# Levels four and five of a triangular inverse on two 64x64 array quarters, per-head masking passes, and a new order of ScalarE's work

**Trace summary.** How to read it: one execution, slowest core, us unless ns; L and a number is a source line. 1 busy time by engine, 2 the same in 40 slices (tenths; PEclk the granted TensorE clock), 3 DMA queues, 4 the chain that set the end, 5 groups by cost and what they waited for, 6 DMA issues and landing times. The chain is left out here.

```text
span 4465.5 us, 75494 instructions
## 1 busy us (share of the span) xinstructions
PE 3443.2 (77%) x22612; PEld 2720.3 (61%) x22612; DVE 2813.7 (63%) x5624; ACT 1830.4 (41%) x5603; POOL 1666.8 (37%) x1427
## 2 busy tenths in 40 slices
PE   3599999999999999999994953988434437439885
PEld 1388878887888888888884632765322225317663
DVE  5478877787878787788875546322079965464220
ACT  2355555555555556555552430322132232302221
POOL 0134333433334333343331000788614411006887
PEclk9799999999999999999997865888766659658887
DMA  1322223222222223222222012233400000122333
GB/s 48 85 68 68 63 66 76 68 64 64 68 73 69 64 63 77 66 68 63 71 66 55 5 41 83 40 41 41 69 3 0 0 6 0 39 85 36 40 41 36
DMA packets 512744, 231.98 MB, mean 52 GB/s; under 512 B 217857, under 2 KB 488193, under 8 KB 512386
## 3 DMA queue, kind: packets, MB, share of 16 engines
q1 hardware_dynamic: 467042, 193.79, 16.9%
q0 software_dynamic: 45056, 33.59, 5.8%
q10 hardware_dynamic: 288, 0.13, 0.0%
HBM read 149.57 MB, written 77.86 MB: 51 GB/s over the span
## 5 line engine op out<-in xcount | busy, mean ns | idle before, releaser
L866 POOL TENSOR_TENSOR gd_delta_d<-gd_decay_b,gd_end_decay 128x512 f32<-128x512 f32 x128 | 187.2, 1483 | 684.9 <-DVE gd_decay_b L984 684.9
L623 PE MATMUL gd_W<-gd_w_all,gd_ht 128*128 128x512 f32 x768 | 372.0, 608 | 25.5 <-POOL gd_ht L854 19.5
L861 POOL COPY gd_end_decay<-gd_decay 128x4 f32<-128x4 f32 x128 | 45.8, 358 | 713.3 <-DVE gd_beta_k L939 713.3
L611 PEld LDWEIGHTS gd_Y<-gd_inv,gd_neg_lt 128*128 128x128 f32 x2048 | 242.5, 193 | 85.5 <-DMA gd_inv<-inv_dram 72.3
L611 PE MATMUL gd_Y<-gd_inv,gd_neg_lt 128*128 128x128 f32 x2048 | 260.1, 281 | 35.2 <-DMA gd_inv<-inv_dram 33.8
L911 DVE COPY_PREDICATED gd_inv_t<-gd_mask_t,gd_Z 128x256 f32<-128x256 int32 x256 | 110.2, 431 | 276.8 <-PE gd_Z L614 274.7
L614 PE MATMUL gd_Z<-gd_inv_t,gd_y_s 128*128 128x64 f32 x2048 | 247.0, 274 | 2.5 <-DMA gd_inv_t<-inv_dram 1.6
L614 PEld LDWEIGHTS gd_Z<-gd_inv_t,gd_y_s 128*128 128x128 f32 x2048 | 240.3, 193 | 5.5 <-issue 3.1
L770 ACT ACTIVATE gd_q_s<-gd_W 128x512 f32<-128x512 f32 x128 | 76.3, 597 | 391.2 <-PE gd_W L623 391.2
L927 DVE TENSOR_TENSOR_SCAN gd_decay<-gd_alpha,gd_four_ident 128x512 f32<-128x512 f32 x128 | 227.4, 1815 | 0.5 <-DMA gd_alpha<-alpha_dram 0.4
L1445 POOL DMA_INDIRECT out_x<-moe2x_made,moe2x_token x128 | 211.3, 1650 | 41.3 <-issue 37.5
(11 more groups left out here) (436 smaller groups left out, 9690.5 us busy)
## 6 DMA issues: line engine op xcount, KB each, us to landing
gd_alpha<-alpha_dram SPq DMA_DIRECT2D x64, 512.0 KB, 3.7
neg_dram<-gd_neg_lt SPq DMA_DIRECT2D x128, 256.0 KB, 2.4
gd_inv<-inv_dram SPq DMA_DIRECT2D x64, 512.0 KB, 4.3
gd_inv_t<-inv_dram SPq DMA_DIRECT2D x64, 512.0 KB, 5.5
inv_dram<-gd_base_w SPq DMA_DIRECT2D x128, 64.0 KB, 2.6
moe_rows<-nm_stage SPq DMA_DIRECT2D x32, 256.0 KB, 2.3
gd_base_a<-neg_dram SPq DMA_DIRECT2D x64, 64.0 KB, 2.8
moe_acc<-m_X SPq DMA_DIRECT2D x1, 4096.0 KB
```

The lines of the kernel that those rows point to most:

```text
L611: return lambda out, h: nc.tensor.matmul(out, lhsT[:, h, :], rhs_[:, h, :], start=True, stop=True)
L623: nc.tensor.matmul(bank[bank_of(name, g)][:, :], ht[:, :], w_all[:, n, g * 512:(g + 1) * 512], start=True, stop=True).then_inc(filled[bank ...
L866: tt(delta_d[g][:, :, :], delta[g][:, :, :], bc(end_decay[c % 2][:, g, :], P), ALU.mult).then_inc(made["delta_decayed"], 1)
```

**Starting point.**

| what | value |
| --- | --- |
| time, median of 3 runs (lowest to highest) | 4464.26 us (4460.53 to 4465.44) |
| the profiled execution: its time, its span | 4467.24 us, 4465.5 us |
| TensorE matmul busy over the span | 3443.2 us (77%) |
| VectorE busy | 2813.7 us (63%) |
| ScalarE busy | 1830.4 us (41%) |
| GpSimd busy | 1666.8 us (37%) |

**Task.**

```python
def step(Sst, inp):                      # over the 512 tokens, for 16 sequences and 8 heads
    q_t, k_t, v_t, a_t, b_t = inp
    Sst = Sst * a_t[..., None, None]
    kv = jnp.einsum('bhd,bhde->bhe', k_t, Sst)
    delta = (v_t - kv) * b_t[..., None]
    Sst = Sst + jnp.einsum('bhd,bhe->bhde', k_t, delta)
    o_t = jnp.einsum('bhd,bhde->bhe', q_t, Sst) * scale
    return (Sst, o_t)
...
o = rms_norm(o) * o_norm_w * jax.nn.silu(gate)
return o.reshape(b, s, H * DV) @ Wo
```

**Patch.** Levels 4 and 5 of the merge use only the two diagonal 64x64 corners of a head's matrix: each product of 128x128 becomes two products on tiles of the array at (0, 0) and (64, 64), in turn, with 32 moving columns each. Results, copies and masks shrink to match. The masking of the keys' products and the forming of the right-hand side, which were separate passes over four heads (one on GpSimd, two on VectorE), become one VectorE instruction per head; signs move so that the right-hand side is made negative. Scaling what the queries read from the state, and the last scaling of the output, go from VectorE to ScalarE, one instruction per head. TensorE's and ScalarE's orders are rearranged; ScalarE takes the roots before level 4, and TensorE's level 4 comes after the keys' products.

```diff
+        order = [("q", AHEAD, "W01"), ("E", PREV, "W23"), ("v", AHEAD, "Y01"), ("PD", PREV, "Z01"), ("dS", PREV, "W01"),
+                 ("k", AHEAD, "Y01"), ("KS", CUR, "W23"), ("k_t", AHEAD, "W01"), ("KK", AHEAD, "Y01"), ("Y4", LEVEL, "Z01"),
+                 ("QS", CUR, "W01"), ("Z4", LEVEL, "Z01"), ("z", AHEAD, "W23"), ("q_t", AHEAD, "Y01"), ("Y5", LEVEL, "Z01"),
+                 ("KQ", AHEAD, "W23"), ("o_t", PREV, "Y01"), ("Z5", LEVEL, "Z01"), ("out", PREV, "Y01"), ("Y6", LEVEL, "W01"),
+                 ("Z6", LEVEL, "W23")]
...
+        CORNERS = (slice(0, HALF), slice(HALF, P))
...
# TensorE, Y of levels 4 and 5 (Z likewise, from y_s and inv_t)
-                            last = mm(neg_lt[c % 2][g], inv[g])(out, h)
+                        for at in CORNERS:
+                            last = nc.tensor.matmul(place_of(f"Y{l}", g)[at, h * 32:(h + 1) * 32], neg_lt[c % 2][g][at, h, at],
+                                                    half(inv[g][at, h:h + 1, at], l, LOW)[:, 0, :, :],
+                                                    start=True, stop=True, tile_position=(at.start, at.start))
...
# ScalarE
+                def by_decay(use, dest, g):
...
+                    for h in range(HG):
+                        last = nc.scalar.activation(dest[g][:, h, :], place_of(use, g)[:, h * P:(h + 1) * P], ACT.Copy,
+                                                    scale=T.g[:, bass.ds(b * TPB + c, 1), g * HG + h].rearrange("p a -> p a"))
...
+                def norm_o(g):
...
+                    for h in range(HG):
+                        last = nc.scalar.activation(o_now[:, h, :], o_now[:, h, :], ACT.Copy, scale=o_unit[:, g, h:h + 1])
...
                 copy_out("q", ahead, q_s, ACT.Silu)
-                copy_out("v", ahead, v_s[other], ACT.Silu)
...
+                copy_out("v", ahead, v_s[other], ACT.Silu)
                 for g in range(NG):
...
                         squares(o[prev[1] % 2][g], sq_o, o_sum[:, g, :]).then_inc(made["o_sums"], 1)
-                level(5)
+                if prev:
+                    for g in range(NG):
+                        wait_full(act, "dS", g, *prev)
+                for g in range(NG):
+                    copy_out("k", ahead, k_s[other], ACT.Silu, g)
+                    key_squares(g)
+                copy_out("k_t", ahead, k_t)
...
+                level(4)
+                if prev:
                     for g in range(NG):
-                        wait_made(act, "o_gated", *prev, g)
+                        norm_o(g)
                 copy_out("z", ahead, z_s[other], ACT.Silu)
                 copy_out("q_t", ahead, q_t)
+                level(5)
+                by_decay("QS", o[par], 0)
...
                 copy_out("o_t", prev, o_t)
+                by_decay("QS", o[par], 1)
                 level(6)
# GpSimd
-                    tt(decay_b[g][:, :, :], decay[g][:, :, :], bc(minus_beta_k[:, g, :], P), ALU.mult).then_inc(made["decay_beta"], 1)
...
# VectorE
+                for h in range(HG):
+                    last = nc.vector.scalar_tensor_tensor(neg_lt[c % 2][g][:, h, :], view("KK", g)[:, h, :], minus_beta_k[c % 2][:, g, h:h + 1],
+                                                          decay[g][:, h, :], ALU.mult, ALU.mult)
...
-                tt(o_now, o_now, bc(o_unit[:, g, :], P), ALU.mult).then_inc(made["o_normed"], 1)
...
                 both(delta_out, PREV, "E")
-                both(scan, AHEAD)
+                if ahead:
+                    scan(0, *ahead)
                 both(o_whole, PREV, "PD")
                 both(state_next, PREV, "dS")
-                level(4)
+                both(o_variance, PREV)
+                if ahead:
+                    scan(1, *ahead)
+                both(minus_rhs, CUR, "KS")
                 if ahead:
                     key_scale(*ahead)
...
                 both(mask_keys, AHEAD, "KK")
...
+                level(4, 0)
+                level(4, 1)
                 if ahead:
                     base_inverse(*ahead, 0)
+                level(5, 0)
+                level(5, 1)
                 both(mask_queries, AHEAD, "KQ")
-                level(6)
+                add_out()
+                level(6, 0)
+                level(6, 1)
                 if ahead:
                     base_inverse(*ahead, 1)
-                add_out()
```

More of the change, by code:

```diff
@@ L402, in gdn_main @@
         o_norm = s.sb("o_norm", [P, 1])
-        mask_t = s.sb("mask_t", [P, LEVELS - 1 - FIRST, P], I32)
+        mask_t = s.sb("mask_t", [P, 1, P], I32)
         four_ident = s.sb("four_ident", [P, HG, P])
@@ L409, in gdn_main @@
         group = lambda name: [s.sb(f"{name}{g}", [P, HG, P]) for g in range(NG)]
-        (q_s, q_t, k_t, decay, decay_b, y_s, state, rhs, delta_d, o_t) = (group(n) for n in (
-            "q_s", "q_t", "k_t", "decay", "decay_b", "y_s", "state", "rhs", "delta_d", "o_t"))
+        (q_s, q_t, k_t, decay, delta, y_s, state, rhs, delta_d, o_t) = (group(n) for n in (
+            "q_s", "q_t", "k_t", "decay", "delta", "y_s", "state", "rhs", "delta_d", "o_t"))
         whole = lambda name: s.sb(name, [P, NG, HG, P])
@@ L430, in gdn_main @@
         by_token = lambda t, heads: t[heads, 0:P * P].rearrange("h (p n) -> p h n", n=P)
-        delta = decay_b
         k_s, z_s, v_s, attn_t, o = ([group(f"{n}{par}_") for par in range(2)] for n in (
@@ L438, in gdn_main @@
         table = lambda name: s.sb(name, [P, NG, HG])
-        sum_q, beta_k = ([table(f"{n}{i}") for i in range(count)] for n, count in (("sum_q", TPB), ("beta_k", 2)))
-        sum_k, root_k, per_square, minus_beta_k, o_sum, o_var, o_root, o_unit = (table(n) for n in (
-            "sum_k", "root_k", "per_square", "minus_beta_k", "o_sum", "o_var", "o_root", "o_unit"))
+        sum_q, minus_beta_k = ([table(f"{n}{i}") for i in range(count)] for n, count in (("sum_q", TPB), ("minus_beta_k", 2)))
+        sum_k, root_k, minus_root_k, per_square, o_sum, o_var, o_root, o_unit = (table(n) for n in (
+            "sum_k", "root_k", "minus_root_k", "per_square", "o_sum", "o_var", "o_root", "o_unit"))
         LV = range(FIRST, LEVELS)
@@ L472, in gdn_main @@
         corner_turned = [s.sem(f"corner_turned{g}") for g in range(NG)]
-        loaded, prepared, alpha_in, wait_taken, copy_wait_taken, corner_wait_taken = (
-            s.sem(n) for n in ("loaded", "prepared", "alpha_in", "wait_taken", "copy_wait_taken", "corner_wait_taken"))
+        loaded, prepared, alpha_in, wait_taken, copy_wait_taken, corner_wait_taken, scale_wait_taken = (
+            s.sem(n) for n in ("loaded", "prepared", "alpha_in", "wait_taken", "copy_wait_taken", "corner_wait_taken", "scale_wait_taken"))
         (zeroed, neg_out, base_in, base_link, base_out, inv_in, inv_t_in) = (
@@ L484, in gdn_main, with narrow, place_of @@
         HALF = P // 2
+        CORNERS = (slice(0, HALF), slice(HALF, P))
+        QUARTERS = (slice(0, 32), slice(HALF, HALF + 32))
+        def narrow(x, l):
+            return x.rearrange("p (h a s) -> p h a s", h=HG, s=1 << l)
+        def place_of(use, g):
+            return bank[place[use, g][0]]
         def half(x, l, which):
@@ L518, in wait_made @@
         def wait_made(eng, name, b, c, g):
-            if name in ("rhs_ready", "state_decayed"):
+            if name == "state_decayed":
                 assert c > 0
@@ L611, in mm @@
                 return lambda out, h: nc.tensor.matmul(out, lhsT[:, h, :], rhs_[:, h, :], start=True, stop=True)
-            def mm_half(lhsT, rhs_, l, which):
-                return lambda out, h: nc.tensor.matmul(
-                    out, lhsT[:, h, :], half(rhs_[:, :, :], l, which)[:, h, :, :], start=True, stop=True)
             def turn(x):
@@ L651, in error @@
                 wait_drained(pe, f"Z{LEVELS - 1}", g, b, c)
-                if c:
-                    wait_made(pe, "rhs_ready", b, c, g)
-                else:
+                assert place["KS", g][0] == place["E", g][0]
+                if not c:
                     wait_made(pe, "v_scaled", b, c, g)
@@ L712, in low @@
                         pe.wait_ge(corner_turned[g], TPB * b + c + 1)
-                        pe.sem_inc(corner_wait_taken, 1)
+                    pe.sem_inc(corner_wait_taken, 1)
                     for h in range(HG):
-                        out = bank[f"Y{g}"][:, h * P:(h + 1) * P]
+                        out = place_of(f"Y{l}", g)[:, h * P:(h + 1) * P]
                         if l == LEVELS - 1:
@@ L727, in high @@
                         pe.wait_ge(inv_t_in, 16 * (TPB * b + c) + 16)
-                    elif l == LEVELS - 1:
-                        pe.sem_inc(corner_wait_taken, 1)
+                    pe.sem_inc(corner_wait_taken, 1)
                     for h in range(HG):
-                        out = bank[f"Z{g}"][:, h * 64:(h + 1) * 64]
+                        out = place_of(f"Z{l}", g)[:, h * 64:(h + 1) * 64]
                         if l == LEVELS - 1:
@@ L734, in high @@
```

(153 more changed lines are left out.)

21 lines of the change are left out of this document (6 added, 15 removed).

**Outcome.** Change in run time: -2.6%.

The changed kernel takes 4349.31 us (median of 4 runs, 4345.58 to 4352.75); the kernel before took 4464.85 us beside it. The ratio is 0.9741, with a 95% interval of 0.9724 to 0.9758: 115 us less, or 1.8 us for each of the 64 tiles. The span of the profiled execution is 4349.4 us.

The account below looks back on a forecast made before the run. The prediction took TensorE to bound the kernel: 190 us saved by the merge's shorter products, about 110 us given back in waits for ScalarE, so 80 us less, 4385 us, with a range of 4280 to 4525 us.

Parts of the forecast that it names:

- TensorE bounds the time, and the relief of VectorE and GpSimd is off the path: Delta net's stretch: TensorE busy 382 of 400 us; scaling taken from VectorE and GpSimd's masking pass do not move the end.
- 1.4 us of state scaling per tile: Scaling of the state taken from VectorE, 1.4 us per tile, said not to lie on TensorE's path.
- The quarters overlap and save 3 us per tile: Merge levels 4 and 5: four products at about 1.2 us each, 0.75 us saved four times, 190 us in all.
- slow case: Quarters do not overlap, products take about 2.15 us, a tile 1 us more, near 4530 us; chance of slower 0.29.
- the danger named as the strongest: In the merge, quarters do not overlap and weight loads go one after the other at 66 to 69 ns.
- ScalarE gives back 1.7 us per tile: New waits for ScalarE, with 16 more scaling instructions per tile, cost 1.7 us per tile, about 110 us.
- The foreseen wait: The turned keys wait for ScalarE, which squares the output first, ahead of the keys' product in front of level 4.
- main sum: Merge saving of 190 us against about 110 us of new waits: 80 us less, near 4385 us.
- forecast of 80 us less: Whole kernel: 80 us less, near 4385 us; chance of faster by over 0.2% was 0.64.
- the merge's term: Saving from the shorter products of levels 4 and 5: 3 us per tile, 190 us in all.
- the waits' term: Loss from new waits for ScalarE ahead of the keys' product: 1.7 us per tile, about 110 us.

**Why the prediction was right, and where its steps were off.**

The forecast was 4385 us, in a range of 4280 to 4525 us; the kernel took 4349 us. The main cause of the 115 us is TensorE's shorter products in levels 4 and 5 of the merge, which bring their gain only together with the rest of the change. With the merge put back at full size, and all else as changed, the kernel took 4459.6 us, 10 us less than the kernel before beside it: some 105 of the 115 us were gone.

**TensorE bounds the time, and the relief of VectorE and GpSimd is off the path: right for the sum, incomplete.** All of the change but the merge was worth 10 us (0.9979, 0.9968 to 0.9991). But the merge without the rest cost 31 us (4500.8 us against 4469.9). TensorE then waited 2.7 us per tile in place of 1.5, an estimated 77 us over 64 tiles, with 44.9 us of 1200 for the inverse against 16.6, and its clock fell from 0.99 to 0.94, an estimated 5% of 35 us per tile or 112 us; together that is more than the merge saves. So the rest brings 10 us by itself and lets the merge's gain through. The prediction looked at TensorE's order alone and did not see the ring beside it: the copy of level 4 on VectorE, the block inverse behind it there, the DMAs that carry the inverse over DRAM, and the products that lead to the next copy of level 4. It took 35.2 us in the run with the merge alone, where a tile with full-size products takes 34.6 us. On such a ring relief of VectorE does count: with most of the output's scaling left out on VectorE the merge alone became 47 us faster, the kernel before only 14 us. Which part of the rest lets the gain through, the orders or the relief, was not tried one by one. The 1.4 us of state scaling per tile that the prediction names holds for the three of four tiles that have it; the mean is 0.95 us, and the sum does not use it.

**The quarters overlap and save 3 us per tile: the right mechanism, a mis-sized term.** The prediction put the product at 1.2 us with overlap, and in its slow case at 2.15 us without. Measured were 1.05 us in turn and 1.36 us with all heads of a group on one quarter first; that kernel took 4402.7 us, still 67 us less than the kernel before. So the danger named as the strongest was none: half the moving columns had been given no saving in it. The four products fell from 7.0 to 4.2 us, but the 128x128 work in front of the quarters took 0.10, 0.19, 0.10 and 0.10 us longer, and the tile at full clock went from 34.62 to 32.48 us: 2.1 us net in place of 3. The Trainium skill, in "TensorEngine Tiling (Array Packing)", section Tiling Modes, says that a change of tiling mode drains TensorE, while another tile in the same mode does not. By that rule a short loss belongs at each change of form, and the trace agrees so far as the 0.10 to 0.19 us; that they are a drain no run here shows.

**ScalarE gives back 1.7 us per tile: wrong in size, by a factor of ten.** The foreseen wait was there, 0.94 us ahead of the keys' product and a mean of 0.27 us ahead of the transpose of the keys, but the old waits that went were nearly as large, 0.47 us per tile for the inverse, 0.48 of 0.63 us at the queries' product and 0.15 us in the last level of the merge. Over all of them TensorE waits 1.67 us per tile after and 1.51 before, 0.16 us more. The prediction's main sum counted new waits, too high, and did not take off the old ones; its slow case did, and has about 0.2 us left for them. Nor would the new wait have been worth its length: with the turned keys copied earlier its 33.8 us of 1200 fell to 7.0, 19.6 us came back elsewhere, and the kernel gained 13 us (4335.9 us).

**The sum.** It is an estimate. 2.14 us saved less 0.16 us of waits is 1.98 us, 127 us over 64 tiles. The granted clock, for which the prediction had no term, is 0.98 in place of 0.99 from 200 to 2200 us; that costs about 1% of 32.5 us, 21 us in all, with as much again in the rounding of the two figures. That leaves 106 us of the 115 measured. The forecast of 80 us less was near by luck in its sizes: the merge's term and the waits' term were both too large and stand against each other.

**What to carry to other kernels.**

Before work is taken from the fullest engine, measure the rings that run beside it. One as long as the tile can take the gain, as it did here for the merge alone, and a rearrangement that is worth little by itself, here 10 us, can decide whether the faster products show in the time. A wait that a change creates must be set against those that it removes, and a sum of waits per tile before and after does that in one line. Small products on parts of the array should be costed with their own moving columns, and each change between array forms should get a price.

**What the runs showed of the hardware.**

- A 64x64 float32 pass with 32 moving columns took 42 ns behind one on the same quarter and 33 ns where the quarters took turns; with 64 columns on one quarter it took 66 ns.
- TensorE's clock fell to its lower level, 1.2 GHz (granted 0.50), after waits of 1.51 and 0.57 us around short products; a product then lasted 3.78 us in place of 2.00. In the changed kernel the same happened after waits of 1.06 and 1.14 us around the keys, where one lasted 3.78 us in place of 2.05. With the merge at full size the waits were nearly as long, some 1.5 us per tile against 1.67, and the clock from 200 to 2200 us was 0.99 against 0.98. That a wait costs more of the clock where the products around it are shorter fits this, but is not shown.
- A VectorE instruction on 4 columns that multiplies two tensors lasted 665 ns while GpSimd was at work, and one of them, from 1065.15 to 1065.99 us, ended where the first of two GpSimd instructions (1064.93 to 1066.97 us) would have ended. A reciprocal on 4 columns in the same run, with one input, lasted 166 ns. That the two engines share a port there is argued, not shown. The Trainium skill, in "SBUF — State Buffer", section SBUF: two separate sides, says that VectorE and GpSimd share a port pair as an exclusive lock: a VectorE instruction with two SBUF inputs, against a GpSimd instruction that reads SBUF, waits for the whole of it if the other started first. The trace agrees so far as this: the 4-column instruction for the variance of the output fell from a mean of 600 to 317 ns when the change gave it another place in VectorE's order and rearranged GpSimd's work.
